# Attention update and gates of a fused language-model layer: operands of small VectorE instructions moved to PSUM, two small steps moved to GpSimd

## The chip, the core and the metric

One NeuronCore of a Trainium2 chip runs the whole kernel as one program. The metric is the device time of one execution in microseconds, as a median over repeated runs. Engines are named as in the profile: PE is TensorE, DVE is VectorE, ACT is ScalarE, POOL is GpSimd, SP is SyncE.

## The reference

32 sequences of 256 tokens pick rows of a table of 1250 rows of 128 numbers. Each row goes through a normalisation, a chunked attention with decay, a second normalisation and a mixture of experts. What matters here, cut to its core:

```
h = pe[ids]                                             # 32 x 256 x 128
q, k, v = split(layernorm(h) @ W + b)                   # chunks of 2 tokens along the sequence
att = (q @ k.T) * inv_sqrt_h * Dsub                     # inside a chunk
att = att / maximum(abs(att.sum(axis=1)), 1.0)[:, None, :]
out = att @ v + (q @ state) * gq                        # state: decayed sum of k.T v of the chunks before
h = h + out
x = layernorm(h)
top_p = two largest of softmax(x @ Wg), divided by their sum     # Wg: 128 x 8
for i in range(2):
    w_in = x * top_p[..., i:i + 1]
    y += sum over 8 experts of gelu(w_in @ W1[e] + b1[e]) @ W2[e]  # 128 -> 512 -> 128
    y += b2.sum(0)
h = h + y
```

## The kernel before

The 8192 tokens are worked in 16 blocks of 512 tokens, that is two sequences, or four tiles of 128 tokens. Each block has a front (gather, attention, normalisation, gates) and an expert part (FFN). The front of block b+1 runs on all engines between the chunks of the FFN of block b, so that the engines' queues hold both. `run_blocks` (line 240) writes out two blocks at the start and two at the end and loops over the twelve between; the last block has no front to run.

The FFN has 32 chunks of 128 hidden units. For each chunk `hidden` (PE) multiplies w1 with x into one of four PSUM banks `z`, in three passes of a reduced-precision format (lines 746 to 748, high and low parts); `scale` (DVE, line 633) multiplies `z` with both gates of every token, which lie spread over the partitions in `gate_all` (named w_raw in the trace, whose memory they use), into `zs`, 1024 wide; `gelus` (ACT, line 439) makes `g`; `add` (POOL, line 348) adds the two gates' halves into `s` (tab_room in the trace); `mix` (PE, line 841) multiplies with w2 into an accumulator, eight chunks later (LAG). For every fourth chunk `mix` uses three passes as well; then ACT makes the high part `s_hi` and DVE the low part `s_lo` (line 546, `s_low`), a subtraction with both operands in SBUF. `zs`, `g` and the banks `z` have four buffers each, so `hidden` of chunk c+4 waits for `scale` of chunk c.

Where a step of the front stands among the chunks is set by hand, in the tables POOL_AT, DVE_AT, ACT_AT and PE_AT (lines 64 to 69). Every engine works its queue in order. On DVE, for the front of block a:

- `att_seq` (line 553, after chunks 5 and 6, one call per sequence): the scores of a sequence lie in PSUM, in the bank `even` or `odd`. Two reductions (`tensor_tensor_reduce`, line 558) multiply the two diagonal 128x128 pieces with `within`, store them as `att_in` in SBUF and sum them into `att_sum`. Then line 560 multiplies all 384 columns with `between` into `att`.
- `att_norm` (line 562, after chunk 7): `att_abs` is the larger of the sum and its negative (line 564), `att_den` the larger of that and 1 (line 567), `att_rden` its reciprocal, all 128x4; then four updates (line 574), 128x128 each: `att` = `att_in` times `att_rden` plus `att`.
- `finish` (chunk 10, the output of block a-2), `residual` (`h_mid`, chunk 11), `statistics` (12), `moments` (13), `shift` (line 538, chunk 15: minus the mean times `rstd`, 128x4), `x_lo` (line 546, chunk 19).
- `top_two` (line 587, chunk 21): four `max` out of the logits in `odd`, then `top_rel`, the difference of the two largest to the largest (line 591, 128x8).
- `gates` (line 594, chunk 23): `top_sum`, `top_rsum`, `gate` (lines 598, 600, 607).

POOL holds `rstd_of` (line 334, a sum and a power, after its chunk 12) and `exps` (line 340, e to the power of `top_rel`, after chunk 20), the additions and the gathers (`gather`, after chunks 2, 4, 6 and 8). ACT holds `normalise` (line 411, chunk 14, waits for the shift) and `x_high` (line 417, chunk 17), whose second copy is `xT`. PE holds the turns (transposes) of q and k, the scores, `y_turn` of the block before (line 778, chunk 10, into the bank `even`), `attend` (line 783, chunk 11, waits for all four updates), `x_turn` (chunk 19), `logit` (22) and `gate_turn` (26).

The update that the change touches:

```python
for n in range(TILES):
    here = att[:, n // 2, diagonal(n)]
    dve.wait_ge(att_between, a * SEQS + (n // 2 + 1))
    dve.scalar_tensor_tensor(out=here, in0=att_in[:, n, :], scalar=att_rden[:, n:n + 1], in1=here,
                             op0=ALU.mult, op1=ALU.add).then_inc(att_ok, 1)
```

Of the kernel before, what the change touches and what calls it, by code (L numbers as in the profile page):

```python
# [37 lines left out]
ALU = mybir.AluOpType  # L38
# [3 lines left out]
P = 128  # L42
# [3 lines left out]
TILES = BLK // P  # L46
SEQS = BLK // SEQ
EXPERTS = 8
# [16 lines left out]
DVE_AT = {"att0": 5, "att1": 6, "att2": 7, "out": 10, "h_mid": 11, "stats": 12, "moments": 13, "shift": 15,  # L65
# [40 lines left out]
def build(nc, tok, pe, w_qkv, b_qkv, w_gate, w1, b1, w2, b2, between_d, within_d, ident_d, out, table_d, gate_d):  # L106
# [9 lines left out]
    with ctx:  # L116
# [5 lines left out]
        def sem(name):  # L122
# [18 lines left out]
        minus_half = sb("minus_half", [P, tab_tiles])  # L141
        warm = sb("warm", [P, TILES])
        eps = sb("eps", [P, tab_tiles])
        euler = sb("euler", [P, TILES, TOPK])
# [18 lines left out]
        rstd = sb("rstd", [P, TILES])  # L163
        minus_shift = sb("minus_shift", [P, TILES])
# [3 lines left out]
        att_in = sb("att_in", [P, TILES, P])  # L168
        att = sb("att", [P, SEQS, SCORE_W])
        att_sum = sb("att_sum", [P, TILES])  # L170
        att_abs = sb("att_abs", [P, TILES])
        att_den = sb("att_den", [P, TILES])
        att_rden = sb("att_rden", [P, TILES])
# [5 lines left out]
        top_rel = sb("top_rel", [P, TILES, TOPK])  # L179
        top_exp = sb("top_exp", [P, TILES, TOPK])  # L180
        top_sum = sb("top_sum", [P, TILES])
        top_rsum = sb("top_rsum", [P, TILES])
# [21 lines left out]


# [17 lines left out]
        stats_ok, moments_ok, var_eps_ok, rstd_ok, shift_ok, normed = (  # L223
            sem(n) for n in ("stats_ok", "moments_ok", "var_eps_ok", "rstd_ok", "shift_ok", "normed"))
        q_psum, q_ok, k_psum, k_ok = (sem(n) for n in ("q_psum", "q_ok", "k_psum", "k_ok"))
        scores, att_in_ok, att_abs_ok, att_den_ok, att_rden_ok, att_between, att_ok = (
            sem(n) for n in ("scores", "att_in_ok", "att_abs_ok", "att_den_ok", "att_rden_ok", "att_between", "att_ok"))
# [90 lines left out]
        def _(pool):  # L318
# [41 lines left out]
            pool.wait_ge(pool_consts, 3)  # L360
# [13 lines left out]
            rstd_of(moments_ok, var_eps_ok, rstd_ok, 0)  # L374
            exps(0)
# [7 lines left out]
            def body(b, par, rows_left=True, front_left=True):  # L383
                for c in range(CHUNKS):
# [16 lines left out]
        def _(act):  # L401
# [50 lines left out]
            act.wait_ge(pool_consts, 3)  # L452
# [69 lines left out]
        def _(dve):  # L522
# [440 lines left out]
```

## Time and profile before

| what | us |
|---|---|
| median of 3 runs (lowest, highest) | 991.14 (990.49, 991.2) |
| the profiled execution, its own time | 990.74 |
| its span | 988.9 |
| busy in the span: PE | 914.2 |
| DVE | 936.0 |
| POOL | 789.5 |
| ACT | 710.0 |

The granted PE clock is 0.985 of full speed over the span. Busy time is what the profiler recorded between an instruction's start and end. It includes time in which an instruction that has started waits for its operands' path, so a row's spread (its smallest, median and largest duration) says more than its mean. Matmuls overlap and their ends are modelled, so PE's own pace is read from the starts of its rows. In a row that merges several instructions (x4) the time is from the first one's start to the last one's end.

### The profile page before, as it was taken

To read this page: it belongs to the slowest core of one execution; us is meant where nothing else is said; L and a number is where in the kernel's file an instruction comes from. 1 tells how busy PE (TensorE), PEld (TensorE's weight loads), DVE (VectorE), ACT (ScalarE), POOL (GpSimd) and SP (SyncE) were. 2 spreads that over 40 slices of the span, in tenths; PEclk is the share of its full clock that TensorE was granted. 3 is DMA by queue.
4 is the path that set the end of the run, shared out by engine and by line. 5 is a ranking of instruction groups with operands and counts; after the bars stand their busy time and mean duration, and the time that the engine had idled before them with its cause. 6 is when DMAs were issued, how large, how long until landed. Compare 5 with 4: busy or idle time off the path is not lost.

```text
span 988.9 us, 13829 instructions
## 1 busy us (share of the span) xinstructions
PE 914.2 (92%) x3502; PEld 602.6 (61%) x3502; DVE 936.0 (95%) x1293; ACT 710.0 (72%) x820; POOL 789.5 (80%) x653
## 2 busy tenths in 40 slices
PE   6598999899998998989999898998999899899998
PEld 5365656566565665656566565665666566566664
DVE  4689999999999999999999999999999999999996
ACT  2466868586786867778586786867778586787885
POOL 3567978788887887978788887887878788886995
PEclk9989999999999999999999999999999999999999
DMA  8710110101011010100101011010100101000000
GB/s 234 151 43 1 43 32 22 54 23 32 22 33 42 21 53 0 47 27 21 53 21 32 21 33 41 21 53 1 52 21 21 53 21 34 19 21 12 22 12 11
DMA packets 29116, 36.60 MB, mean 37 GB/s; under 512 B 10349, under 2 KB 20593, under 8 KB 29090
## 3 DMA queue, kind: packets, MB, share of 16 engines
q1 hardware_dynamic: 24162, 20.30, 7.3%
q0 software_dynamic: 4928, 15.99, 6.0%
q8 instruction: 11, 0.18, 0.1%
q14 instruction: 15, 0.12, 0.0%
HBM read 29.47 MB, written 6.82 MB: 37 GB/s over the span
## 4 chain that ended last, share of the span: by engine, by line
DVE 38%; PE 31%; issue 17%; ACT 8%; DMA 3%; POOL 2%; DVEq 1%; ACTq 0%; POOLq 0%
DVE zs L633 23%; PE acc L841 12%; ACT g L439 5%; DVE s_lo L546 5%; PE z L746 4%; PE z L748 4%; PE z L747 4%; DMA w_raw<-gate_by_token 2%; DVE att_abs L564 1%; DVE att L574 1%; DVE stats L525 1%; ACT xn L414 1%; PE even L753 1%; PE acc L746 1%; DVE h_mid L581 1%
## 5 line engine op out<-in xcount | busy, mean ns | idle before, releaser
L348 POOL TENSOR_TENSOR tab_room<-g 128x512 f32<-128x512 f32 x512 | 665.7, 1319 | 130.1 <-ACT g L439 123.0
L439 ACT ACTIVATE g<-zs,cols 128x1024 f32<-128x1024 f32 x512 | 576.8, 1146 | 237.4 <-DVE zs L633 228.7
L633 DVE TENSOR_TENSOR zs<-z,w_raw 128x1024 f32<-128x1024 f32 x512 | 602.3, 1210 | 14.5 <-PE z L748 6.2
L841 PE MATMUL acc<-tab_room,w_sb 128*128 128x512 f32 x768 | 395.3, 597 | 0.0
L746 PE MATMUL z<-x_hi,w_hi 128*128 128x512 f32 x512 | 311.7, 609 | 18.1 <-DVE zs L633 17.2
L748 PE MATMUL z<-x_hi,w_lo 128*128 128x512 f32 x512 | 204.9, 400 | 0.0
L747 PE MATMUL z<-x_lo,w_hi 128*128 128x512 f32 x512 | 204.1, 399 | 0.0
L841 PEld LDWEIGHTS acc<-tab_room,w_sb 128*128 128x128 f32 x768 | 146.3, 191 | 35.8 <-issue 1.9
L746 PEld LDWEIGHTS z<-x_hi,w_hi 128*128 128x128 f32 x512 | 98.2, 192 | 105.7 <-DVE zs L633 66.1
L546 DVE TENSOR_TENSOR s_lo<-tab_room,s_hi 128x512 fp32r<-128x512 f32 x128 | 140.4, 1097 | 0.2 <-ACT s_hi L405 0.2
L747 PEld LDWEIGHTS z<-x_lo,w_hi 128*128 128x128 f32 x512 | 98.7, 193 | 55.7 <-issue 50.7
L748 PEld LDWEIGHTS z<-x_hi,w_lo 128*128 128x128 f32 x512 | 97.7, 191 | 23.0
L405 ACT ACTIVATE s_hi<-tab_room 128x512 fp32r<-128x512 f32 x128 | 78.9, 616 | 0.0
L330 POOL DMA_INDIRECT rows<-row_q_k_v_by_id,ids_now x60 | 62.5, 1042 | 10.0 <-issue 6.2
L746 PE MATMUL acc<-s_hi,w_hi 128*128 128x512 f32 x128 | 52.8, 412 | 10.5 <-DVE s_lo L546 10.5
L748 PE MATMUL acc<-s_hi,w_lo 128*128 128x512 f32 x128 | 50.1, 392 | 0.0
L747 PE MATMUL acc<-s_lo,w_hi 128*128 128x512 f32 x128 | 50.1, 392 | 0.0
L574 DVE SCALAR_TENSOR_TENSOR att<-att_in,att_rden,att 128x128 f32<-128x128 f32 x64 | 43.6, 740 | 0.9 <-DVE att_rden L569 0.4
L746 PEld LDWEIGHTS acc<-s_hi,w_hi 128*128 128x128 f32 x128 | 24.0, 188 | 21.8 <-DVE s_lo L546 16.6
L342 POOL TENSOR_TENSOR top_exp<-euler,top_rel 128x8 f32<-128x8 f32 x16 | 27.3, 1704 | 8.2 <-DVE top_rel L591 7.0
L414 ACT ACTIVATE xn<-h_mid,minus_shift,rstd 128x128 f32<-128x128 f32 x64 | 26.4, 483 | 3.2 <-DVE minus_shift L541 3.2
L564 DVE SCALAR_TENSOR_TENSOR att_abs<-att_sum 128x4 f32<-128x4 f32 x16 | 28.7, 1792 | 0.0
(108 smaller groups left out, 588.8 us busy)
## 6 DMA issues: line engine op xcount, KB each, us to landing
w_raw<-gate_by_token SPq DMA_DIRECT2D x15, 512.0 KB, 3.7
out_h<-w_raw SPq DMA_DIRECT2D x16, 256.0 KB, 3.5
row_q_k_v_by_id<-tab_room SPq DMA_DIRECT2D x5, 448.0 KB
w_raw<-in_L_ffn_W SPq DMA_DIRECT2D x1, 2048.0 KB, 8.5
rows<-row_q_k_v_by_id,ids_now POOLq DMA_INDIRECT x60, 3.5
tab_room<-in_L_tok_pe SPq DMA_DIRECT2D x2, 280.0 KB
row_q_k_v_by_id<-tab_room SPq DMA_DIRECT2D x5, 52.0 KB
gate_by_token<-gate_rows SPq DMA_DIRECT2D x15, 4.0 KB
```

Source lines behind the costliest of these rows:

```text
L330: pool.indirect_dma_start(out=dst, out_offset=None, in_=table, in_offset=bass.IndirectOffsetOnAxis(ap=ids_now[:, t:t + 1], axis=0)).then_i ...
L348: pool.tensor_tensor(s[:, c % SBUFS, :], g[:, c % ZBUFS, 0, :], g[:, c % ZBUFS, 1, :], ALU.add).then_inc(s_ok, 1)
L405: act.activation(dst, src, ACT.Copy).then_inc(done, 1)
L439: act.activation(g[:, c % ZBUFS], zs[:, c % ZBUFS], ACT.Gelu, bias=b1_col[:, c:c + 1]).then_inc(g_ok, 1)
L546: dve.tensor_tensor(dst, full, hi.bitcast(F32), ALU.subtract).then_inc(done, 1)
L564: dve.scalar_tensor_tensor(out=att_abs[:], in0=att_sum[:], scalar=-1.0, in1=att_sum[:], op0=ALU.mult, op1=ALU.max).then_inc(att_abs_ok, 1)
L574: dve.scalar_tensor_tensor(out=here, in0=att_in[:, n, :], scalar=att_rden[:, n:n + 1], in1=here, op0=ALU.mult, op1=ALU.add).then_inc(att_o ...
L633: dve.tensor_tensor(zs[:, c % ZBUFS], both, gate_all[:, par], ALU.mult).then_inc(zs_ok, 1)
L746: te.matmul(psum, w_hi, m_hi, start=start, stop=False)
L747: te.matmul(psum, w_hi, m_lo, start=False, stop=False)
L748: return te.matmul(psum, w_lo, m_hi, start=False, stop=stop)
L841: mm = te.matmul(acc[par][:], w2_sb[:, c, :], s[:, c % SBUFS, :], **ends)
```

## The change

Three things are changed.

The attention update: the product with `between` is made first, then the two reductions write their result back into the PSUM bank that they read. The small quantities are kept in PSUM as well, in columns of the bank `odd` behind the scores: the negative of the sum, the denominator (the larger of sum, 1 and the negative) and its reciprocal. Each of the four updates takes the inner part out of PSUM.

The gates: `top_sum` and `top_rsum` lie in `odd` behind the logits. `top_exp` of the largest is 1 always, so POOL writes that constant once, and the power is taken for the second largest alone (4 columns in place of 8).

POOL: the shift is made there behind `rstd`, as two multiplications, and the difference of the two largest logits ahead of the power. Two constants more are set at the start. With the banks in use for longer, PE's turn of y waits for the second update (in place of the first product), and its first turn of k for the gates (in place of `top_rel`).

```diff
-DVE_AT = {"att0": 5, "att1": 6, "att2": 7, "out": 10, "h_mid": 11, "stats": 12, "moments": 13, "shift": 15,
+DVE_AT = {"att0": 5, "att1": 6, "att2": 7, "out": 10, "h_mid": 11, "stats": 12, "moments": 13,
...
+        att_neg, att_den, att_rden = (odd[:, SCORE_W + n * TILES:SCORE_W + (n + 1) * TILES] for n in range(3))
+        top_sum, top_rsum = (odd[:, n * TILES:(n + 1) * TILES] for n in (EXPERTS, EXPERTS + 1))
...
+            def shift_of(a):
+                pool.tensor_tensor(minus_mean[:], mean_var[:, :, 0], minus_one[:], ALU.mult).then_inc(minus_mean_ok, 1)
+                pool.wait_ge(minus_mean_ok, a + 1)
+                pool.wait_ge(rstd_ok, a + 1)
+                pool.tensor_tensor(minus_shift[:], minus_mean[:], rstd[:], ALU.mult).then_inc(shift_ok, 1)
+
             def exps(a):
+                pool.wait_ge(top_ok, a * TILES + TILES)
+                pool.tensor_tensor(top_rel[:], top[:, :, 1], top[:, :, 0], ALU.subtract).then_inc(top_rel_ok, 1)
                 pool.wait_ge(top_rel_ok, a + 1)
-                pool.tensor_tensor(top_exp[:], euler[:], top_rel[:], ALU.pow).then_inc(top_exp_ok, 1)
+                pool.tensor_tensor(top_exp[:, 1], euler[:], top_rel[:], ALU.pow).then_inc(top_exp_ok, 1)
...
-            def shift(a):
-
-                dve.wait_ge(rstd_ok, a + 1)
-                dve.scalar_tensor_tensor(out=minus_shift[:], in0=mean_var[:, :, 0], scalar=-1.0, in1=rstd[:],
-                                         op0=ALU.mult, op1=ALU.mult).then_inc(shift_ok, 1)
-
...
+                dve.tensor_tensor(att[:, r, :], bank[:, 0:SCORE_W], between[:], ALU.mult).then_inc(att_between, 1)
+                dve.wait_ge(att_between, a * SEQS + (r + 1))
                 for n in (2 * r, 2 * r + 1):
-                    dve.tensor_tensor_reduce(att_in[:, n, :], bank[:, diagonal(n)], within[:], 1.0, 0.0,
+                    dve.tensor_tensor_reduce(bank[:, diagonal(n)], bank[:, diagonal(n)], within[:], 1.0, 0.0,
                                              ALU.mult, ALU.add, att_sum[:, n:n + 1]).then_inc(att_in_ok, 1)
-                dve.tensor_tensor(att[:, r, :], bank[:, 0:SCORE_W], between[:], ALU.mult).then_inc(att_between, 1)
 
             def att_norm(a):
                 dve.wait_ge(att_in_ok, a * TILES + TILES)
-                dve.scalar_tensor_tensor(out=att_abs[:], in0=att_sum[:], scalar=-1.0, in1=att_sum[:],
-                                         op0=ALU.mult, op1=ALU.max).then_inc(att_abs_ok, 1)
-                dve.wait_ge(att_abs_ok, a + 1)
-                dve.tensor_scalar(att_den[:], att_abs[:], 1.0, None, ALU.max).then_inc(att_den_ok, 1)
+                dve.tensor_scalar(att_neg, att_sum[:], -1.0, None, ALU.mult).then_inc(att_neg_ok, 1)
+                dve.wait_ge(att_neg_ok, a + 1)
+                dve.scalar_tensor_tensor(out=att_den, in0=att_sum[:], scalar=1.0, in1=att_neg,
+                                         op0=ALU.max, op1=ALU.max).then_inc(att_den_ok, 1)
                 dve.wait_ge(att_den_ok, a + 1)
-                dve.reciprocal(att_rden[:], att_den[:]).then_inc(att_rden_ok, 1)
+                dve.reciprocal(att_rden, att_den).then_inc(att_rden_ok, 1)
                 dve.wait_ge(att_rden_ok, a + 1)
                 for n in range(TILES):
-                    here = att[:, n // 2, diagonal(n)]
-                    dve.wait_ge(att_between, a * SEQS + (n // 2 + 1))
-                    dve.scalar_tensor_tensor(out=here, in0=att_in[:, n, :], scalar=att_rden[:, n:n + 1], in1=here,
+                    here, inner = att[:, n // 2, diagonal(n)], (even, odd)[n // 2][:, diagonal(n)]
+                    dve.scalar_tensor_tensor(out=here, in0=inner, scalar=att_rden[:, n:n + 1], in1=here,
                                              op0=ALU.mult, op1=ALU.add).then_inc(att_ok, 1)
...
                     dve.max(top[:, t, :], odd[:, t * EXPERTS:(t + 1) * EXPERTS]).then_inc(top_ok, 1)
-                dve.wait_ge(top_ok, a * TILES + TILES)
-                dve.tensor_tensor(top_rel[:], top[:, :, 0:TOPK], top[:, :, 0:1].broadcast_to([P, TILES, TOPK]),
-                                  ALU.subtract).then_inc(top_rel_ok, 1)
...
-                dve.tensor_tensor(top_sum[:], top_exp[:, :, 0], top_exp[:, :, 1], ALU.add).then_inc(top_sum_ok, 1)
+                dve.tensor_scalar(top_sum, top_exp[:, 1], 1.0, None, ALU.add).then_inc(top_sum_ok, 1)
                 dve.wait_ge(top_sum_ok, a + 1)
-                dve.reciprocal(top_rsum[:], top_sum[:]).then_inc(top_rsum_ok, 1)
+                dve.reciprocal(top_rsum, top_sum).then_inc(top_rsum_ok, 1)
...
-                    te.wait_ge(top_rel_ok, a)
+                    te.wait_ge(gate_ok, a)
...
-                            y_turn(b - 1, att_between, a * SEQS + 1)
+                            y_turn(b - 1, att_ok, a * TILES + 2)
```

On DVE the first sequence's part of `att_seq` in the loop (ISA rows are the reductions, with a row of their own for the sum that each leaves), before:

```order
L558 ISA att_in,att_sum<-even,within 128x128
L558 ISA att_sum 128x1
L558 ISA att_in,att_sum<-even,within 128x128
L558 ISA att_sum 128x1
L560 TENSOR_TENSOR att<-even,between 128x384
```

and now:

```order
L562 TENSOR_TENSOR att<-even,between 128x384
L565 ISA even,att_sum<-even,within 128x128
L565 ISA att_sum 128x1
L565 ISA even,att_sum<-even,within 128x128
L565 ISA att_sum 128x1
```

The product has moved ahead of the reductions, and these write into the bank `even` itself. `att_norm` on DVE, before:

```order
L563 ISA
L564 SCALAR_TENSOR_TENSOR att_abs<-att_sum 128x4
L566 REGISTER_ALU
L567 TENSOR_SCALAR att_den<-att_abs 128x4
L569 RECIPROCAL att_rden<-att_den 128x4
L574 SCALAR_TENSOR_TENSOR att<-att_in,att_rden,att 128x128 x4
```

and now (the small quantities are columns of `odd`; the ISA and REGISTER_ALU rows set up waits):

```order
L569 ISA
L570 TENSOR_SCALAR odd<-att_sum 128x4
L571 REGISTER_ALU
L572 SCALAR_TENSOR_TENSOR odd<-att_sum,odd 128x4
L575 RECIPROCAL odd<-odd 128x4
L579 SCALAR_TENSOR_TENSOR att<-even,odd,att 128x128 x2
L579 SCALAR_TENSOR_TENSOR att<-odd,att 128x128 x2
```

The count of instructions is the same; every one but the negation reads an operand out of PSUM. On POOL, behind the addition of chunk 12 in the loop, there are now two instructions more ahead of the next addition:

```order
L355 TENSOR_TENSOR tab_room<-g 128x512
L334 ISA
L335 TENSOR_TENSOR var_eps<-mean_var,eps 128x4
L337 TENSOR_TENSOR rstd<-var_eps,minus_half 128x4
L340 TENSOR_TENSOR minus_mean<-mean_var,minus_one 128x4
L343 TENSOR_TENSOR minus_shift<-minus_mean,rstd 128x4
L352 REGISTER_ALU
L355 TENSOR_TENSOR tab_room<-g 128x512
```

`minus_mean` and `minus_shift` have come from DVE, where one instruction made the shift.

## Rows read from the trace of the kernel before

**Rows 1.** Windows: us, then busy time of PE, PEld, DVE, ACT, POOL (instructions), PE clock, DMA, GB/s.

```profile
513.00:572.00 59.00, 55.18 (x214) 36.13 (x213) 57.97 (x78) 43.57 (x50) 48.64 (x41) 1.00 0.11 31
```

**Rows 2.** Timeline of DVE, one period: start us, us, engine, line, operation, count [idle before].

```profile
533.95 2.10 DVE L564 SCALAR_TENSOR_TENSOR att_abs<-att_sum 128x4 f32<-128x4 f32 x1
536.08 0.17 DVE L567 TENSOR_SCALAR att_den<-att_abs 128x4 f32<-128x4 f32 x1
...
536.50 2.89 DVE L574 SCALAR_TENSOR_TENSOR att<-att_in,att_rden,att 128x128 f32<-128x128 f32 x4
539.32 1.21 DVE L633 TENSOR_TENSOR zs<-z,w_raw 128x1024 f32<-128x1024 f32 x1
...
553.20 0.55 DVE L541 SCALAR_TENSOR_TENSOR minus_shift<-mean_var,rstd 128x4 f32<-128x4 f32 x1
...
559.55 0.69 DVE L546 TENSOR_TENSOR x_lo<-even,x_hi 128x512 fp32r<-128x512 f32 x1 [0.63 <-ACT xT L420]
...
563.93 0.96 DVE L591 TENSOR_TENSOR top_rel<-top 128x8 f32<-128x8 f32 x1
...
567.08 0.81 DVE L598 TENSOR_TENSOR top_sum<-top_exp 128x4 f32<-128x4 f32 x1
...
569.04 1.21 DVE L633 TENSOR_TENSOR zs<-z,w_raw 128x1024 f32<-128x1024 f32 x1
...
592.98 2.12 DVE L564 SCALAR_TENSOR_TENSOR att_abs<-att_sum 128x4 f32<-128x4 f32 x1
```

**Rows 3.** Instructions by tile: count, duration in ns (minimum/median/maximum), first and last start.

```profile
L564 DVE SCALAR_TENSOR_TENSOR att_abs<-att_sum x16: 153/2094/2115, 23.8 to 888.1; 128x4 f32<-128x4 f32 x16
L574 DVE SCALAR_TENSOR_TENSOR att<-att_in,att_rden,att x64: 336/340/2115, 24.7 to 891.1; 128x128 f32<-128x128 f32 x64
L546 DVE TENSOR_TENSOR s_lo<-tab_room,s_hi x128: 674/1035/3602, 55.5 to 978.0; 128x512 fp32r<-128x512 f32 x128
L546 DVE TENSOR_TENSOR x_lo<-even,x_hi x16: 691/692/693, 36.7 to 911.1; 128x512 fp32r<-128x512 f32 x16
L560 DVE TENSOR_TENSOR att<-even,between x16: 546/547/554, 22.4 to 884.5; 128x384 f32<-128x384 f32 x16
```

**Rows 4.** Waits: engine, tile, line <- what it waited for: us in total, times, longest.

```profile
PEld z L746 <- DVE zs L633: 66.1, 135, 1.7
```

**Rows 5.** Timelines of DVE and of POOL, first block, then one period of the loop.

```profile
72.62 3.60 DVE L546 TENSOR_TENSOR s_lo<-tab_room,s_hi 128x512 fp32r<-128x512 f32 x1
...
70.67 4.99 POOL L348 TENSOR_TENSOR tab_room<-g 128x512 f32<-128x512 f32 x4
...
533.49 2.53 POOL L348 TENSOR_TENSOR tab_room<-g 128x512 f32<-128x512 f32 x2
...
551.12 0.20 POOL L336 TENSOR_TENSOR var_eps<-mean_var,eps 128x4 f32<-128x4 f32 x1 [1.43 <-DVE mean_var L536]
551.40 1.05 POOL L338 TENSOR_TENSOR rstd<-var_eps,minus_half 128x4 f32<-128x4 f32 x1
...
564.97 1.65 POOL L342 TENSOR_TENSOR top_exp<-euler,top_rel 128x8 f32<-128x8 f32 x1
```

**Rows 6.** Chain of waits, loop and last block: start us, us, what.

```profile
503.05 0.81 PE odd L804 x8
...
520.96 0.44 PE even L753 x4
...
527.88 0.43 PE even L774 x2
...
948.57 0.23 PE z L746
...
954.62 0.23 PE z L746
```

**Rows 7.** Timeline of PE around the attended product.

```profile
539.45 0.49 PE L788 MATMUL odd<-rows,att 128*128 128x128 f32 x2 [0.65 <-DVE att L574]
...
540.81 0.48 PE L746 MATMUL z<-x_hi,w_hi 128*128 128x512 f32 x1
```

More of the change, by code:

```diff
@@ L141, in build @@
         minus_half = sb("minus_half", [P, tab_tiles])
+        minus_one = sb("minus_one", [P, TILES])
         warm = sb("warm", [P, TILES])
         eps = sb("eps", [P, tab_tiles])
-        euler = sb("euler", [P, TILES, TOPK])
+        euler = sb("euler", [P, TILES])
         tab_room = sb("tab_room", [P, tab_tiles * TAB_W])
@@ L163, in build @@
         rstd = sb("rstd", [P, TILES])
+        minus_mean = sb("minus_mean", [P, TILES])
         minus_shift = sb("minus_shift", [P, TILES])
@@ L167, in build @@
         kT = sb("kT", [P, BLK])
-        att_in = sb("att_in", [P, TILES, P])
         att = sb("att", [P, SEQS, SCORE_W])
         att_sum = sb("att_sum", [P, TILES])
-        att_abs = sb("att_abs", [P, TILES])
-        att_den = sb("att_den", [P, TILES])
-        att_rden = sb("att_rden", [P, TILES])
         h_mid = sb("h_mid", [P, 2, TILES, D])
@@ L178, in build @@
         top = sb("top", [P, TILES, 8])
[L179 to L182, printed above, removed]
+        top_rel = sb("top_rel", [P, TILES])
+        top_exp = sb("top_exp", [P, TOPK, TILES])
         gate = sb("gate", [P, TOPK, TILES])
@@ L222, in build @@
                              "row_xT_psum", "row_xT_ok", "v_psum", "v_ok"))
-        stats_ok, moments_ok, var_eps_ok, rstd_ok, shift_ok, normed = (
-            sem(n) for n in ("stats_ok", "moments_ok", "var_eps_ok", "rstd_ok", "shift_ok", "normed"))
+        stats_ok, moments_ok, var_eps_ok, rstd_ok, minus_mean_ok, shift_ok, normed = (
+            sem(n) for n in ("stats_ok", "moments_ok", "var_eps_ok", "rstd_ok", "minus_mean_ok", "shift_ok", "normed"))
         q_psum, q_ok, k_psum, k_ok = (sem(n) for n in ("q_psum", "q_ok", "k_psum", "k_ok"))
-        scores, att_in_ok, att_abs_ok, att_den_ok, att_rden_ok, att_between, att_ok = (
-            sem(n) for n in ("scores", "att_in_ok", "att_abs_ok", "att_den_ok", "att_rden_ok", "att_between", "att_ok"))
+        scores, att_in_ok, att_neg_ok, att_den_ok, att_rden_ok, att_between, att_ok = (
+            sem(n) for n in ("scores", "att_in_ok", "att_neg_ok", "att_den_ok", "att_rden_ok", "att_between", "att_ok"))
         attended, h_mid_ok = sem("attended"), sem("h_mid_ok")
@@ L359, in _ @@
             pool.memset(euler[:], float(np.e)).then_inc(pool_consts, 1)
-            pool.wait_ge(pool_consts, 3)
+            pool.memset(minus_one[:], -1.0).then_inc(pool_consts, 1)
+            pool.memset(top_exp[:, 0], 1.0).then_inc(pool_consts, 1)
+            pool.wait_ge(pool_consts, 5)
             pool.wait_ge(first_ids_in, 16)
@@ L374, in _ @@
             rstd_of(moments_ok, var_eps_ok, rstd_ok, 0)
+            shift_of(0)
             exps(0)
@@ L394, in body @@
                         rstd_of(moments_ok, var_eps_ok, rstd_ok, b + 1)
+                        shift_of(b + 1)
                     if front_left and c == POOL_AT["exp"]:
@@ L449, in s_high @@
                 round_off(s_hi[:, n % SPLIT_BUFS, :], s[:, c % SBUFS, :], s_hi_ok)
-            act.wait_ge(pool_consts, 3)
+            act.wait_ge(pool_consts, 5)
             act.activation(warm[:], eps[:, 0:TILES], ACT.Gelu).then_inc(warmed, 1)
@@ L606, in gates @@
                     dve.wait_ge(gate_rows_psum, a - 1)
-                dve.tensor_tensor(gate[:], top_exp[:].rearrange("p t k -> p k t"),
-                                  top_rsum[:].rearrange("p (o t) -> p o t", o=1).broadcast_to([P, TOPK, TILES]),
+                dve.tensor_tensor(gate[:], top_exp[:],
+                                  top_rsum.rearrange("p (o t) -> p o t", o=1).broadcast_to([P, TOPK, TILES]),
                                   ALU.mult).then_inc(gate_ok, 1)
@@ L690, in _ @@
             tab_late(range(TAB_EARLY, TAB_EARLY + 2))
-            shift(0)
             tab_late(range(TAB_EARLY + 2, tab_tiles))
@@ L726, in body @@
                         moments(moments_ok)
-                    if front_left and c == DVE_AT["shift"]:
-                        shift(a)
                     if front_left and c == DVE_AT["x_lo"]:
```

## The prediction

> **What bounds the kernel now.** I read the busy shares first, then one period of the loop. In a window of one block's length VectorE (DVE) is busy 57.97 of 59.00 us, TensorE (PE) 55.18 and POOL 48.64 [rows 1]. That alone doesn't tell which of DVE and PE sets the pace, because a busy PE need not be a PE at its peak: its matmuls overlap, and their ends are modelled. The DVE row by row shows the period: the instruction that begins the attention update starts at 533.95 and again at 592.98, so a block takes 59.03 us [rows 2]; the last one starts at 888.1 [rows 3], six periods of 59.03 after 533.95, so the pace is steady. In that period DVE has one gap worth naming, 0.63 us ahead of `x_lo` [rows 2]. PE in turn waits for DVE's `zs` 135 times, 66.1 us in all, at most 1.7 us at a time [rows 4]. DVE sets the period.
>
> Why DVE is that full is the second thing to see. `att_abs` handles 4 elements per lane and takes between 153 and 2115 ns, median 2094; the update `att` takes 336 at best and 2115 at worst; `s_lo` 674 to 3602. All of these read two operands from SBUF. `x_lo` (PSUM and SBUF, four times the elements) takes 691 to 693, and the 128x384 product with a PSUM operand 546 to 554, in all 16 blocks [rows 3]. What the slow ones wait for shows on POOL: `att_abs` runs from 533.95 to 536.05 while two POOL additions run from 533.49 to 536.02 [rows 2, 5]. It ends when they end. In the first block an `s_lo` that starts at 72.62 takes 3.60 us and ends at 76.22, after a run of four additions that ends at 75.66 [rows 5]. So an instruction with two SBUF operands waits for POOL, one with a PSUM operand doesn't. That is what the change works on.
>
> **The change part by part**, in DVE time per block.
>
> *Attention update.* Now 5.4 us, from 533.95 to the next `zs` at 539.32 [rows 2]. In its place come a one-operand negation (0.17, as `att_den` [rows 2]), a 128x4 maximum with a PSUM operand (0.15, the undisturbed minimum of `att_abs` [rows 3]), the reciprocal (taken as the negation, 0.17), about 0.03 us after each of them for the semaphore (536.05 to 536.08 [rows 2]), and four updates with `inner` and the pointer scalar in PSUM. An update with those operands is not in the trace. Undisturbed in SBUF it takes 0.34, of which 0.07 overlaps with the next (539.39 against 539.32 [rows 2]), so 0.27 each; the smallest it could be by elements is a third of the 0.55 product, 0.18 [rows 3], and the largest 0.34 with no overlap. I take 0.27, 1.1 for four, since the count of elements is the same. Sum 1.7, saved 3.7 (3.4 to 4.0).
>
> *Order of the product.* The between-chunk product now runs ahead of the two reductions, and DVE waits for it, because the reductions overwrite the bank. A wait costs the lost overlap and the semaphore, 0.07 + 0.03: twice per block, 0.2 us added. Writing the reduction's result to PSUM I cost at nothing, up to 0.07 each as an end.
>
> *Shift.* Leaves DVE, where it holds 0.47 us (553.20 to the next row's start, 0.55 less overlap [rows 2]). I book nothing for it. Behind it on DVE is the 0.63 us gap ahead of `x_lo`, which ends with ScalarE's copy `xT`; ScalarE's chain runs through the normalisation and three GELUs behind the `zs` instructions, and DVE arriving 0.47 earlier waits 0.47 longer. If another chain sets that gap, up to 0.47 is gained.
>
> *Logit difference.* Leaves DVE: 0.96 less overlap, 0.88 saved [rows 2].
>
> *Gates.* From 567.08 to 569.04, 1.96 us [rows 2]. Then a one-operand addition, a reciprocal and a product with a PSUM operand, 0.17 each as above, and 0.06 for two semaphores: 0.6, saved 1.35. Against that stands POOL: the power starts at 564.97 right behind an addition and takes 1.65 on 8 elements [rows 5]. It now handles 4 elements, as `rstd` does in about 1.05, after a difference of about 0.2 [rows 5], so it ends near 566.3; DVE, 0.88 earlier, comes at 566.2. I take 0.2 of waiting, leaving 1.15.
>
> The sum is 3.7 - 0.2 + 0.88 + 1.15 = 5.5 us, and DVE's period falls from 59.0 to 53.5.
>
> *What is late next: PE.* In the last block, which has no front, PE runs without a gap: four chunks of the FFN take 6.05 us (948.57 to 954.62 [rows 6]), a block of 32 chunks 48.4. A front adds four turns of 0.44 (q, k, y, x), two scores of 0.65 (0.43 and, for half the columns, 0.22) and the logits of 0.81 [rows 6], the attended product of 1.36 (539.45 to 540.81 [rows 7]) and some 0.2 for the gates' transpose, half a turn: 5.4. PE's period can't fall below 53.8, so it stops 5.2 of the 5.5 us. Two engines within 0.3 us of each other, coupled by four `z` buffers, don't both run full; I add one wait of PE for `zs` of the mean size, 66.1 / 135 = 0.5 [rows 4] (ends: none, and the longest, 1.7). **Period 54.3**, ends 53.8 and 55.5.
>
> *New waits.* The y turn (PE, chunk 10) now waits for the second update, because the even bank is in use until then. Behind it in PE's queue stand the turn, `hidden` of chunk 11 and the attended product. DVE has the `z` of chunks 8 to 10 in hand, three `zs` of 1.14, and the turn and `hidden` take 0.44 + 0.70, so the wait is covered while PE leads by three chunks; with the lead gone it costs the time between the fourth buffer's release and the second update, about 1.1 us, which is inside the upper end. PE's wait ahead of the k turn changes in the first block alone, where the gates are due anyway.
>
> *POOL.* Three small instructions of about 0.2 come (var_eps, of that size, takes 0.20), the power loses 0.6. POOL stays near 49 us a block of 54.3, so I cost it at nothing; the cover is 5 us of POOL idle time per block, and if it fails it is the second rival. In the prologue the shift on POOL adds some 0.3 us ahead of ScalarE's normalisation and the halved power takes as much away.
>
> *Total.* Between the first update in the loop and the last lie 14 periods: 14 x (59.0 - 54.3) = 66 us. The first block, partly held by PE, and the gates behind the last update give 3 more (0 to 4.7). 990.74, the profiled execution's own time, less 69 is **922 us**; the median of the runs is 0.4 above that execution, which changes nothing at this size. The ends of the period give 913 and 939.
>
> On the cost of a PSUM operand: the rows have 692 ns for `x_lo` and 674 for the fastest `s_lo`, the same work without a PSUM operand, so 0.02 us [rows 3]. The Trainium skill (Perfetto Trace Analysis, Optimizing Scalar/DVE Operations) gives a VectorE access to PSUM some 65 ns more overhead than one to SBUF; for the 14 instructions per block that gain a PSUM operand that is an estimate of 0.9 us, and the sum by it would be some 8 us later, near 930. The row speaks against it, and the sum above goes by the row.
>
> **The rivals.**
> - *POOL comes late.* Shift, difference and power sit behind POOL's additions, and POOL has less idle time in a shorter period. One addition more (1.3 us) ahead of the gates and some 0.4 ahead of `xT` make the period 56: 14 x 3.0 + 2 = 44, **946 us**. For it: the power starts right behind an addition already now. Against: 5 us of idle time.
> - *PSUM operands don't spare the update*, since it still reads and writes `att` in SBUF: the first update and `gate` keep their wait, 1.8 + 0.8 us, period 56.3, **951 us**. Against: the 546 to 554 ns of a product with the same mix.
> - *Slower: `s_lo` waits for POOL's runs.* It keeps two SBUF operands, eight times a block, median 1.04 us [rows 3]. With POOL denser its runs of additions get longer, and the 3.60 us of block 0 [rows 5] becomes common. From 1.04 + 5.5 / 8 = 1.73 us on, all is given back; four of eight at 3.60 make the period 53.5 + 10 = 63.5, **1054 us**. Against: 3.60 is the longest of 128, and the last block, which PE paces, lies among them. The Trainium skill (SBUF — State Buffer, Who interferes with whom) has the loser blocked for the winner's one instruction. By that rule `s_lo` could not pass 0.67 + 1.3 = 2.0 us; the 3.60 here is longer, so the rival is priced by the row.
> - *The change doesn't act*: the period is set by a loop through PE and ScalarE, DVE's time just fills it, **991 us**. Against: DVE has no gap to fill.
>
> **How the numbers follow.** Forecast (913 to 939) 0.69; POOL late 0.15; PSUM no help 0.08; `s_lo` 0.05; no effect 0.03. The range takes in the forecast's ends and the first rival, 912 to 946, and leaves out 0.16. A measurement tells a change of 0.2%, 2 us: faster 0.92, the same 0.03, slower 0.05.
>
> **What would show it.** In the changed profile the period between attention updates near 54.3; that stretch of DVE 1.7 us instead of 5.4, each update near 0.34 without a tail; PE issuing nearly without gaps; the gap ahead of `x_lo` about 1.1; `s_lo` still near 1.04. The prediction is wrong in its steps if the update's rows still spread to 2 us, if `s_lo`'s median moves by more than 0.3, or if DVE idles for `top_exp` by more than 0.5 a block.

## The result and the profile after

The changed kernel takes 933.94 us (median of 4 runs, 932.14 to 934.68) against 990.82 us (988.88 to 991.2) for the kernel before on the same chip: a ratio of 0.943 (95% interval 0.941 to 0.945), 56.9 us less. The forecast was 922 us in a range of 912 to 946.

The profiled execution took 934.59 us, its span is 932.8. First the page's busy times (engine, us, share, instructions), then the window of one block, from the first attention instruction to the same one of the next block:

```profile
PE 896.6 (96%) x3502; PEld 603.7 (65%) x3502; DVE 889.1 (95%) x1261; ACT 710.0 (76%) x820; POOL 795.4 (85%) x703
```

```profile
500.52:555.43 54.91, 54.19 (x214) 36.53 (x213) 54.27 (x77) 43.61 (x50) 49.26 (x44) 1.00 0.11 34
```

The block takes 54.91 us where it took 59.0 [rows 1], and between the first update in the loop and the last, 14 periods fill 769.56 us, 54.97 each. In the kernel before the same 14 filled 825.99 us, 59.00 each. The difference of 56.4 us is all of the gain; the two profiled executions are 56.2 us apart.

One period of VectorE, from its timeline; it answers to [rows 2]:

```profile
504.88 0.16 DVE L570 TENSOR_SCALAR odd<-att_sum 128x4 f32<-128x4 f32 x1
505.08 0.17 DVE L572 SCALAR_TENSOR_TENSOR odd<-att_sum,odd 128x4 f32<-128x4 f32 x1
505.28 0.19 DVE L575 RECIPROCAL odd<-odd 128x4 f32<-128x4 f32 x1
505.50 0.62 DVE L579 SCALAR_TENSOR_TENSOR att<-even,odd,att 128x128 f32<-128x128 f32 x2
506.04 0.61 DVE L579 SCALAR_TENSOR_TENSOR att<-odd,att 128x128 f32<-128x128 f32 x2
506.56 1.21 DVE L635 TENSOR_TENSOR zs<-z,w_raw 128x1024 f32<-128x1024 f32 x1
507.69 1.94 DVE L551 TENSOR_TENSOR s_lo<-tab_room,s_hi 128x512 fp32r<-128x512 f32 x1
...
515.27 1.45 DVE L551 TENSOR_TENSOR s_lo<-tab_room,s_hi 128x512 fp32r<-128x512 f32 x1
...
518.84 0.37 DVE L547 BATCH_NORM_AGGREGATE mean_var<-stats 128x2 f32<-128x6 f32 x4
...
522.49 1.60 DVE L551 TENSOR_TENSOR s_lo<-tab_room,s_hi 128x512 fp32r<-128x512 f32 x1
...
527.68 0.69 DVE L551 TENSOR_TENSOR x_lo<-even,x_hi 128x512 fp32r<-128x512 f32 x1 [0.20 <-ACT xT L431]
...
534.30 0.17 DVE L600 TENSOR_SCALAR odd<-top_exp 128x4 f32<-128x4 f32 x1
534.50 0.19 DVE L602 RECIPROCAL odd<-odd 128x4 f32<-128x4 f32 x1
534.72 0.16 DVE L609 TENSOR_TENSOR gate<-top_exp,odd 128x8 f32<-128x8 f32 x1
...
536.03 1.31 DVE L551 TENSOR_TENSOR s_lo<-tab_room,s_hi 128x512 fp32r<-128x512 f32 x1
...
559.79 0.15 DVE L570 TENSOR_SCALAR odd<-att_sum 128x4 f32<-128x4 f32 x1
```

The update's stretch is 1.68 us (504.88 to 506.56) where it was 5.4 [rows 2], and the gates' instructions no longer wait. But the `s_lo` behind the update now takes 1.94 us and the one behind the gates 1.31. What the first of them waits for shows on POOL:

```profile
506.79 0.97 POOL L329 DMA_INDIRECT rows<-row_q_k_v_by_id,ids_now  x1 [0.16 <-issue]
507.78 1.29 POOL L355 TENSOR_TENSOR tab_room<-g 128x512 f32<-128x512 f32 x1
```

It starts just before the gather ends, and ends at 509.63, 0.56 us after the addition has ended. This holds throughout: 123 of the 128 `s_lo` of the changed kernel take more than 0.75 us, and every one of them ends 0.55 or 0.56 us after the end of an instruction of POOL. In the kernel before it was 80 of 128, with the same 0.55 or 0.56.

For the period of [rows 2] the timeline of before has for the same places:

```profile
540.45 0.68 DVE L546 TENSOR_TENSOR s_lo<-tab_room,s_hi 128x512 fp32r<-128x512 f32 x1
...
546.77 1.78 DVE L546 TENSOR_TENSOR s_lo<-tab_room,s_hi 128x512 fp32r<-128x512 f32 x1
...
550.67 0.37 DVE L536 BATCH_NORM_AGGREGATE mean_var<-stats 128x2 f32<-128x6 f32 x4
...
554.80 0.72 DVE L546 TENSOR_TENSOR s_lo<-tab_room,s_hi 128x512 fp32r<-128x512 f32 x1
...
570.17 0.71 DVE L546 TENSOR_TENSOR s_lo<-tab_room,s_hi 128x512 fp32r<-128x512 f32 x1
```

With these starts the period can be cut at four marks that both kernels have, which tells where each microsecond went:

| stretch of VectorE | before | after | difference, and what makes it |
|---|---|---|---|
| start of the update to `mean_var` | 16.72 | 13.96 | -2.76: update -3.7, the `s_lo` behind it +1.26, the next `s_lo` -0.33 |
| `mean_var` to `x_lo` | 8.88 | 8.84 | -0.04: shift -0.47, gap -0.43, `s_lo` +0.88 |
| `x_lo` to the gates' end | 9.49 | 7.21 | -2.28: logit difference and gates |
| gates' end to the next update | 23.94 | 24.90 | +0.96: the `s_lo` behind the gates +0.60, the two `att_seq` +0.32 |
| sum | 59.03 | 54.91 | -4.12 |

Instructions by tile (count, ns as minimum/median/maximum), the answers to [rows 3], and with them the two instructions that now write PSUM:

```profile
L579 DVE SCALAR_TENSOR_TENSOR att<-even,odd,att x32: 345/351/356, 23.3 to 835.1; 128x128 f32<-128x128 f32 x32
...
L551 DVE TENSOR_TENSOR s_lo<-tab_room,s_hi x128: 681/1295/3599, 55.7 to 922.1; 128x512 fp32r<-128x512 f32 x128
...
L565 DVE CUSTOM_DVE_ANT_0 even<-even,within x32: 299/316/334, 21.0 to 830.6; 128x128 f32<-128x128 f32 x32
...
L565 DVE DVE_READ_ACCUMULATOR2_ANT att_sum<- x64: 140/142/145, 21.2 to 833.0; 128x1 f32 x64
```

The update's spread is gone (345 to 356 ns). `s_lo`'s median rose from 1035 to 1295 ns. The reductions' medians were 278 and, for the sum that they leave, 76 ns before; with their result in PSUM they are 316 and 142. Waits (total us, times, longest), the answer to [rows 4], and the new wait of y's turn:

```profile
PEld z L745 <- DVE zs L635: 28.4, 54, 1.5
```

PE waits for `zs` 54 times instead of 135. The turn of y waited for the second update 9 times, 2.2 us in all.

### The profile page after: what moved, and what is told of

It is laid out like the page before. It is cut to its first block, busy times and chain, and to the rows that moved or that the text cites. A ratio compares the mean times of both kernels' runs of the same rounds, so it can differ in the third digit from the quotient of the medians.

```text
span 932.8 us, 13847 instructions
## 1 busy us (share of the span) xinstructions
PE 896.6 (96%) x3502; PEld 603.7 (65%) x3502; DVE 889.1 (95%) x1261; ACT 710.0 (76%) x820; POOL 795.4 (85%) x703
## 4 chain that ended last, share of the span: by engine, by line
PE 59%; DVE 26%; issue 11%; POOL 1%; DMA 1%; DVEq 1%; ACT 0%; POOLq 0%; ACTq 0%
PE acc L840 23%; DVE zs L635 15%; PE z L745 9%; PE z L747 8%; PE z L746 8%; DVE s_lo L551 3%; PE acc L747 2%; PE acc L746 2%; PE acc L745 2%; PE even L752 1%; PE odd L803 1%; DVE att L562 1%; DVE stats L536 1%; DVE w_lo L551 1%; DVE att L579 1%
## 5 line engine op out<-in xcount | busy, mean ns | idle before, releaser
L355 POOL TENSOR_TENSOR tab_room<-g 128x512 f32<-128x512 f32 x512 | 673.8, 1336 | 66.7 <-ACT g L450 59.5
L635 DVE TENSOR_TENSOR zs<-z,w_raw 128x1024 f32<-128x1024 f32 x512 | 602.1, 1212 | 13.4 <-PE z L747 8.5
L551 DVE TENSOR_TENSOR s_lo<-tab_room,s_hi 128x512 fp32r<-128x512 f32 x128 | 175.3, 1369 | 0.7 <-ACT s_hi L416 0.4
L745 PEld LDWEIGHTS z<-x_hi,w_hi 128*128 128x128 f32 x512 | 97.7, 191 | 90.2 <-issue 55.2
L746 PEld LDWEIGHTS acc<-s_lo,w_hi 128*128 128x128 f32 x128 | 24.1, 188 | 6.1 <-issue 0.5
L747 PEld LDWEIGHTS acc<-s_hi,w_lo 128*128 128x128 f32 x128 | 24.0, 188 | 5.4
L335 POOL TENSOR_TENSOR var_eps<-mean_var,eps 128x4 f32<-128x4 f32 x17 | 3.4, 202 | 25.3 <-DVE mean_var L547 25.3
```

Of the source, the lines that this page charges most:

```text
L355: pool.tensor_tensor(s[:, c % SBUFS, :], g[:, c % ZBUFS, 0, :], g[:, c % ZBUFS, 1, :], ALU.add).then_inc(s_ok, 1)
L551: dve.tensor_tensor(dst, full, hi.bitcast(F32), ALU.subtract).then_inc(done, 1)
L635: dve.tensor_tensor(zs[:, c % ZBUFS], both, gate_all[:, par], ALU.mult).then_inc(zs_ok, 1)
L745: te.matmul(psum, w_hi, m_hi, start=start, stop=False)
L746: te.matmul(psum, w_hi, m_lo, start=False, stop=False)
L747: return te.matmul(psum, w_lo, m_hi, start=False, stop=stop)
```

## The experiments

Two theories stood at the start. S: VectorE still sets the period, and its time includes `s_lo`'s waits for POOL, which came back where the update no longer waits. P: PE with its coupling to VectorE sets 55.0 us, and what `s_lo` waits is filling. The ratios below are to the kernel before, timed beside each run.

### The parts alone

`e1_attention_only` is the kernel before with the new attention update alone, `e2_gates_and_pool_only` the changed kernel with the old update, `e3_shift_on_vector` the changed kernel with the shift back on VectorE:

```diff
# e3
-"moments": 13,
+"moments": 13, "shift": 15,
...
-                        shift_of(b + 1)
...
+                    if front_left and c == DVE_AT["shift"]:
+                        shift(a)
```

> The kernel before with the attention part of the change alone. Two theories of the changed kernel. Theory S: DVE still sets its period (54.9 to 55.1 us), because the edits took 6.5 us from DVE and longer waits of s_lo (mean 1.37 us in place of 1.10, eight a block) gave 2.2 back. Theory P: PE with its coupling to DVE sets 55.0, and s_lo's longer waits only fill time in which DVE would idle. Here the attention part takes 5.37 - 1.68 from DVE and adds 2 x 0.16 for the product's new place: 3.4 us a block. S: period 55.7 and 944 us if s_lo stays at 1.10, up to 57 and 962 if it grows here already. P: as the changed kernel's floor of 55.0 is near, 55.0 to 55.7 and 935 to 944, with s_lo not mattering.

> The changed kernel without the attention part: gates with an operand in PSUM, shift and logit difference on POOL. S: DVE loses 0.88 + 1.34 and, for the shift with the gap behind it, 0 (as predicted) to 0.9 us: period 56.8 to 55.9, 960 to 947 us with s_lo at 1.10; if POOL's three small instructions are what lengthens s_lo, s_lo's mean is near 1.37 here too and the time 975 or more. P says the same of DVE here, since the period lies above 55.

> The changed kernel with the shift back on DVE (two SBUF operands, chunk 15). The prediction booked 0 for the shift, since ScalarE's chain would make DVE wait as much longer ahead of x_lo: by that 934 us, within 3. By the changed trace, in which the gap ahead of x_lo shrank from 0.63 to 0.2, the shift is worth 0.5 to 0.9 us a block under S: 941 to 947 us. Under P DVE's 0.5 to 0.9 would be absorbed by s_lo's waits: 934 to 938.

Measured: 966.48 us (ratio 0.977, interval 0.975 to 0.978), 971.87 us (0.982, 0.9805 to 0.984) and 939.86 us (0.948, 0.946 to 0.951). In all three the periods alternate, because the loop's body holds two blocks: five times, at each turn of the loop, 1.5 to 2.2 us more pass (9.6 us in all in e1, 7.6 in e2 and in e3). Neither the kernel before nor the changed one has that cost. No expectation had it either, and all three times lie outside what was expected. The undisturbed period is 56.58 with the update alone, 57.30 with the rest alone, 54.90 with the shift on VectorE.

So the update alone saves 59.03 - 56.58 = 2.45 us a block, the rest 1.73, together 4.18 against 4.12 for both: in undisturbed periods the parts add up, and each has its own loss. In the kernels' times they don't: 23.2 and 17.8 us make 41 of the 57, and the 16 us that are missing are about the 17 us of the turns. With the update alone `mean_var` follows 13.94 us behind the update's start (522.30 and 536.24), as in the changed kernel, and the `s_lo` behind the update takes 1.93 on average; with the rest alone that one stays at 0.68 and the one behind the gates takes 1.28. Each `s_lo` grew with the cut directly ahead of it.

The shift is worth nothing in an undisturbed period (54.90 against 54.91). Where it is on VectorE, `x_lo` starts 8.88 us behind `mean_var`, as before; where it is on POOL, 8.84. Yet e3 is 5.9 us slower than the changed kernel. Its profiled execution took 943.81 us, 9.2 more than that of the changed kernel; 7.6 of them lie at the turns, the rest ahead of the first update of the loop. Its other executions took 935.68 to 940.05.

### The same subtraction, with and without an SBUF operand

`e4_s_lo_from_psum` makes `s_lo` ahead of the `zs` of its place and takes the bank `z` as second operand; it leaves out the true low part of s. `e5_s_lo_ahead` has it at the same place with the true operand. In both it waits for that bank first.

```diff
-                    scale(b, par, c)
                     if c - LO_LAG in SPLIT_CHUNKS:
                         s_low(b, c - LO_LAG)
...
+                    scale(b, par, c)
...
# e4: second operand z[zc % ZBUFS][:]; e5: s_hi[:, n % SPLIT_BUFS, :]
```

> The changed kernel with s_lo made ahead of the chunk's zs and subtracting the bank z of that chunk in place of s_hi; so the true low part of the split chunks is left out, and s_lo has one operand in PSUM. Theory S (DVE with the waits of s_lo sets the period): s_lo falls to 0.69 us, DVE loses 8 x 0.6 = 5 us, and PE's own 53.8 remains: period 53.8 to 54.3, 917 to 925 us. Theory P (PE with its coupling sets 55.0): 931 to 936 us.

> The control of the run before: s_lo ahead of the zs of its chunk, with s_hi as in the changed kernel. S: s_lo still waits for POOL, mean 1.2 to 1.5 us, period 54.5 to 56 and 927 to 948 us. P: 934 within 4, whatever s_lo's mean.

Measured: 919.21 us (0.928, 0.9265 to 0.930) and 1043.22 us (1.055, 1.052 to 1.057). The second is far outside of every expectation, and slower than the kernel before. The tile `s_lo` in the trace of e4, then of e5:

```profile
L628 DVE TENSOR_TENSOR s_lo<-tab_room,z x127: 674/687/690, 55.4 to 902.3; 128x512 fp32r<-128x512 f32 x127
```

```profile
L628 DVE TENSOR_TENSOR s_lo<-tab_room,s_hi x127: 791/1550/3912, 52.8 to 1023.6; 128x512 fp32r<-128x512 f32 x127
```

The two kernels differ in one operand. With PSUM 127 instances lie within 16 ns; with SBUF the same subtraction takes up to 3.9 us. All instances together take 87.0 us in e4 and 213.2 in e5, 126.2 more, and the kernel takes 124.0 more: nearly every microsecond of waiting is one of the kernel's. The period is 54.17 in e4 and 62.34 in e5. Against the changed kernel, e5 has 38 us more of `s_lo` (213.2 against 175.3) and 66 more of idle time ahead of it (66.9 against 0.7, 59.1 of it for ACT's `s_hi`), 104 of the 109 us between them. e4 has the same idle time (67.5), and is still 15 us faster than the changed kernel. This settles S against P: with `s_lo`'s waits gone the period falls below 54.9, and stops at 54.17, just above the 53.8 reckoned for PE.

### Fewer split chunks

Three kernels make fewer chunks in high and low parts, so their output is less exact: `e6_seven_split` seven at another spacing, `e10_seven_split_even` seven, `e12_six_split_even` six at the old one.

```diff
-SPLIT_CHUNKS = range(0, CHUNKS, 4)
# e6
+SPLIT_CHUNKS = range(0, CHUNKS, 5)
# e10
+SPLIT_CHUNKS = range(0, 28, 4)
# e12
+SPLIT_CHUNKS = range(4, 28, 4)
```

> The changed kernel with every fifth chunk split in place of every fourth: seven s_lo a block in place of eight, the eighth chunk goes to PE as an ordinary one (0.86 in place of 0.69 us). S: DVE loses 1.37 us a block (53.6), PE gains 0.17 (54.0), the period falls to 54.1 to 54.6 and the time to 921 to 928 us. P: PE's floor and with it the period rise by 0.17, 936 us.

> The changed kernel with seven split chunks (0, 4, ... 24), spaced as before, so without the stall of the earlier kernel with seven, in which chunk 30 and chunk 0 came too close for the two buffers. S: DVE loses one s_lo (1.04 at that place), PE gains 0.17: period 54.0 to 54.5, 920 to 927 us. P: 936 us.

> The changed kernel with six chunks split in place of eight (4, 8, ..., 24): two s_lo, two s_hi and two low products less in a block, so the output is less exact. The run with seven gave 926.7 us, with VectorE's idle time ahead of zs up from 13 to 26 us. If PE is now what bounds it, the second chunk taken out gives back PE's own share alone: 918 to 925 us, s_lo's idle time at none and VectorE waiting more for z (over 35 us). If VectorE with s_lo's waits still bounds it, a further 1.3 us in each of 16 blocks goes: 904 to 912 us.

e6 took 976.78 us (0.9865, 0.985 to 0.988) and tells nothing of the question: chunk 30 and chunk 0 of the next block stand so close that the two `s_hi` buffers are both in use, and ACT waits 64.9 us for PE to free one. Its `s_lo` hardly wait (median 692 ns), yet VectorE idles 59.5 us for `s_hi`.

e10 took 926.74 us (0.936, 0.934 to 0.938): 7 us faster than the changed kernel, as S says, and the fastest kernel here apart from e4. Its period is 54.30; VectorE's idle time ahead of `zs` has risen from 13.4 to 26.0 us, so PE is next.

e12 took 932.99 us (0.942, 0.939 to 0.944), outside both expectations, with less work than e10. Its first three periods in the loop are 54.26 to 54.27, then one of 55.23 comes, and the rest stay at 55.2 to 55.4. The windows of an early and of a late block (columns as in [rows 1]):

```profile
170.52:224.78 54.26, 54.26 (x213) 36.32 (x212) 50.75 (x74) 42.99 (x48) 48.28 (x44) 1.00 0.12 35
500.20:555.55 55.35, 54.55 (x213) 36.19 (x212) 53.65 (x75) 42.62 (x48) 48.58 (x44) 1.00 0.11 33
```

The early block is PE's: busy without a gap, with VectorE at 50.75. In the late one VectorE is busy 2.9 us longer with one instruction more in the window, and the clock is the same. What changed between them is again `s_lo`, and POOL shows why. VectorE, then POOL, in a late block of e12:

```profile
501.87 1.21 DVE L635 TENSOR_TENSOR zs<-z,w_raw 128x1024 f32<-128x1024 f32 x1
503.00 3.44 DVE L551 TENSOR_TENSOR s_lo<-tab_room,s_hi 128x512 fp32r<-128x512 f32 x1
```

```profile
503.39 2.50 POOL L355 TENSOR_TENSOR tab_room<-g 128x512 f32<-128x512 f32 x2
506.05 1.24 POOL L329 DMA_INDIRECT rows<-row_q_k_v_by_id,ids_now  x1 [0.16 <-issue]
```

The subtraction starts at 503.00 and ends at 506.44, 0.55 us after two additions of POOL have ended. The work taken out came back as a longer wait at one place.

### The length of POOL's instructions

```diff
# e8
-pool.tensor_tensor(s[...], g[..., 0, :], g[..., 1, :], ALU.add)
+pool.tensor_tensor(s[..., 0:h], g[..., 0, 0:h], g[..., 1, 0:h], ALU.add)
+pool.tensor_tensor(s[..., h:], g[..., 0, h:], g[..., 1, h:], ALU.add)
```

> The changed kernel with GpSimd's addition of each chunk made in two halves of 256 columns, so each of its instructions holds about half as long. Question: does s_lo wait for one GpSimd instruction, or for as many as stand behind one another? If for the one in flight: s_lo's mean falls from 1.37 to about 1.03 (the wait above its own 0.68 is halved), its longest stays under about 1.4, and DVE loses 128 x 0.34 = 44 us, of which PE's own bound leaves 15 to 20 to be gained: 914 to 922 us. If for the run of additions: the longest stays at 3 to 3.6, the mean at 1.3 to 1.45, and the time within 930 to 940 us, or above if two halves take GpSimd much longer than one whole (0.1 us more for each chunk would be 51 us of GpSimd, which is 85% busy).

Measured: 946.74 us (0.957, 0.955 to 0.959). The tile `s_lo` and POOL's additions (groups: busy us, mean ns, idle before) in e8:

```profile
L552 DVE TENSOR_TENSOR s_lo<-tab_room,s_hi x128: 683/876/1267, 57.1 to 935.0; 128x512 fp32r<-128x512 f32 x128
```

```profile
L356 POOL TENSOR_TENSOR tab_room<-g 128x256 f32<-128x256 f32 x512 | 407.6, 796 | 10.3 <-ACT g L451 5.0 <-POOL ids_now L321 3.3
L357 POOL TENSOR_TENSOR tab_room<-g 128x256 f32<-128x256 f32 x512 | 392.4, 766 | 0.0
```

The longest `s_lo` is 1.27, its own 0.68 and 0.59 of waiting, less than one half addition; the mean fell from 1.37 to 0.93 us. So here each of the 92 that wait gets in behind the one instruction under way, although the other half follows with no wait. The kernel gained nothing from it: the halves take 800.0 us in place of the whole additions' 673.8, POOL is busy 53.7 us in a window of 55, the period is 56.1, and VectorE idles instead for `xT` (24.5 us), `s_hi` (18.6) and `top_exp` (15.7). POOL has become the bound.

### Where `s_lo` stands

`e9_lo_lag5` makes each `s_lo` one chunk later. `e11_pairs` splits the chunks 0, 1, 8, 9, 16, 17, 24 and 25 and makes both `s_lo` of a pair behind one another.

```diff
# e9
-HI_LAG, LO_LAG = 2, 4
+HI_LAG, LO_LAG = 2, 5
# e11
+SPLIT_CHUNKS = [0, 1, 8, 9, 16, 17, 24, 25]
...
+                    if c - PAIR_LAG in SPLIT_CHUNKS[0::2]:
+                        s_low(b, c - PAIR_LAG)
+                        s_low(b, c - PAIR_LAG + 1)
```

> The changed kernel with every s_lo made one chunk later on VectorE (LO_LAG 5 in place of 4), so that none of them stands directly behind the updates, the shift's old place or the gates. If what VectorE is spared comes back at whichever two-SBUF instruction is next, wherever it stands: s_lo's mean stays 1.25 to 1.45 and the time 928 to 940 us. If only the four s_lo directly behind the shortened stretches pay, by their position: their extra 2.4 us in a block go, s_lo's mean falls to about 1.1, and the time to 918 to 925 us, where PE's work bounds it.

> The changed kernel with the eight split chunks in four pairs (0, 1, 8, 9, 16, 17, 24, 25) and both s_lo of a pair one behind the other. By the reading that a two-operand instruction waits for the end of POOL's additions and that the next one is then free (0.68 behind the updates before, 1.94 now that these wait for nothing), the first of a pair takes 1.3 to 2.0 us and the second 0.65 to 0.7: mean 1.0 to 1.3, DVE loses 0.5 to 3 us a block, 918 to 930 us. If every s_lo waits by itself the second takes as long as the first, mean 1.3 to 1.5, 932 to 945 us.

e9 took 943.61 us (0.953, 0.951 to 0.955) and e11 944.64 us (0.955, 0.953 to 0.957), both slower than expected. In both the time in `s_lo` fell (from 175.3 us in all to 156.5 in e9 and 154.7 in e11) and the period rose to 55.6. From VectorE's timeline of e9:

```profile
512.51 2.45 DVE L551 TENSOR_TENSOR s_lo<-tab_room,s_hi 128x512 fp32r<-128x512 f32 x1
...
522.57 0.37 DVE L547 BATCH_NORM_AGGREGATE mean_var<-stats 128x2 f32<-128x6 f32 x4
...
527.35 0.68 DVE L551 TENSOR_TENSOR s_lo<-tab_room,s_hi 128x512 fp32r<-128x512 f32 x1
...
531.41 0.69 DVE L551 TENSOR_TENSOR x_lo<-even,x_hi 128x512 fp32r<-128x512 f32 x1 [1.11 <-ACT xT L431]
...
534.26 1.22 DVE L635 TENSOR_TENSOR zs<-z,w_raw 128x1024 f32<-128x1024 f32 x1 [1.03 <-PE odd L803]
```

Two things are to be seen. The `s_lo` two `zs` behind the update waits as well, 2.45 us: to move it from the place directly behind the cut doesn't spare it. And the one ahead of `x_lo` does not wait here, but `x_lo` still starts 8.84 us behind `mean_var`; the gap ahead of it is 1.11 instead of 0.20. What ends that stretch is ScalarE's `xT`, whether or not VectorE waits in it. (Its length is not the same in every kernel: 8.32 us in e11, which has no `s_lo` there, 10.9 in e8, where POOL is late.) The further 1.03 us ahead of a `zs`, which ends with PE's logits, is new in both kernels, 17.4 and 16.7 us in all; why PE is late there was not settled. A second wait is new: PE's weight loads for `mix` of a split chunk wait for `s_lo` itself, 30.6 us in e9 and 24.2 in e11, against 2.3 in the changed kernel. So both runs also changed how far `s_lo` runs ahead of PE, and their times don't tell of its place on VectorE alone.

The pairs of e11 don't show a rule that the second is free. Behind the update the two take 1.9 to 2.0 and 0.68 us; in the next pair either the first or the second waits, in turn from block to block; in the third both do (1.36 and 1.78).

## Why the prediction came out as it did

The mechanism was right, but one term was missing from the sum. **Instructions with two SBUF operands wait for POOL here, the same with a PSUM operand don't**: the rows of the update show it, e4 against e5 for one operand of one subtraction, and every `s_lo` that takes longer than 0.75 us, before and after, ends 0.55 or 0.56 us behind an instruction of POOL. The time missed by 12 us: the period is 54.97, not 54.3 (14 x 0.67 = 9), and first block and tail gave nothing where 3 were reckoned. That the period missed by no more is partly luck: VectorE's own sum was 1.4 us too low, and the forecast had put the period 0.8 above it, for PE's floor and one wait of PE, and neither sets the period now. Step by step:

- **Attention update**: 1.7 us forecast, 1.68 measured; 3.7 saved.
- **Order of the product**: 0.2 forecast, 0.32 measured (`att_seq` of one sequence 1.04 us against 0.88). The wait was in the sum; the result's way into PSUM, booked at nothing, was not nothing: each reduction 38 ns and each sum 66 ns longer. The Trainium skill (Perfetto Trace Analysis, Optimizing Scalar/DVE Operations) has some 65 ns more for a VectorE access to PSUM than for one to SBUF. The 66 ns are close to that, but the sum's row itself writes SBUF (`att_sum`), so that it is the same cost is not shown. The updates, which read PSUM twice, went from 340 to 351 ns, and there the row of `x_lo` was the better guide.
- **Shift**: forecast at nothing, and in an undisturbed period that is what it gave, for the reason named: ScalarE's chain ends that stretch, 8.84 to 8.88 us behind `mean_var` in six kernels (before, the changed one, e1, e2, e3, e9). The gap was to grow to 1.1; it shrank to 0.20, because the `s_lo` inside the stretch took up 0.88 us of waiting. In e9, where that `s_lo` doesn't wait, the gap is 1.11. In the whole kernel e3 without this part is 5.9 us slower, mostly by the loop's turns, which the prediction did not have and whose cause is open.
- **Logit difference and gates**: 0.88 + 1.15 = 2.03 forecast, 2.28 measured; the 0.2 us of waiting for POOL's power did not come, no idle time stands ahead of the gates' first row.
- **`s_lo` unchanged: this step failed.** The prediction made no term for it, and named a median moved by more than 0.3 as what would prove it wrong; the median moved by 0.26, just short of it, and the mean by 0.27 (1.097 to 1.369). On the path that is 1.26 - 0.33 behind the update and 0.60 behind the gates, 1.5 us a block; the 0.88 ahead of `x_lo` cost nothing. VectorE's own sum was to be 53.5 and became 54.9, so VectorE, not PE, still sets the period.
- **PE next**: the floor of 53.8 plus 0.5 of coupling could not show in the changed kernel. With `s_lo` spared (e4) the period is 54.17 and the time 919 us, near the forecast's 54.3 and 922.
- **New waits, POOL**: y's turn 2.2 us in all; POOL busy 49.3 of 54.9 us. The rival "POOL comes late" did not happen in the changed kernel, but did in e8, where POOL is the bound, at 947 us.
- **First block and tail**: 3 forecast, none found. The first update of the loop starts at 64.62 where it started at 62.15, so the start lost 2.5 us, and the part behind the last update gained 2.1 (100.8 to 98.6). One place shows: an `s_lo` at 55.71 takes 3.49 us where its like took 1.54.
- **The slower rival** (`s_lo` waits for POOL's runs) named the instruction that did pay, at a larger size: the mean became 1.37 us where 1.73 was break-even. Its reason, longer runs of additions on a denser POOL, is not what the runs show: in e2, with POOL's new instructions and the old update, the `s_lo` behind the update stays at 0.68; in e1, with the new update and POOL's old program, it takes 1.93. What differs is whether a wait has just been cut ahead of it. e5 reached a mean of 1.68 and 1043 us, where the rival had 1054, but 66 of the 109 us that it lost against the changed kernel are idle time ahead of `s_lo`, which is not the rival's mechanism. The one-instruction rule of the Trainium skill (SBUF — State Buffer, Who interferes with whom), by which the loser is blocked for the winner's whole instruction, agrees with e8, where no wait reaches one half addition, and with the 1.94 behind the update; it doesn't hold for the 3.60 in the first block, which the changed kernel repeats, nor for e12's 3.44, which outlasts two additions.
- **PSUM operands don't spare the update**: this rival did not happen, the updates take 344 to 356 ns. Its own terms add up to a period of 56.1 us, not 56.3.

## What to carry to other kernels

When a wait for a shared path is taken off one instruction, look at the next instruction that needs that path, and put a term for it in the sum: here two of the `s_lo` took back 1.5 of the 6 us freed on the way. Give an instruction a PSUM operand where it costs no extra pass, and spend that on the instructions with the most instances first: the 128 `s_lo` still hold 175.3 us where 128 x 0.68 = 87 would do. When a stretch is ended by another engine's chain, measure it from mark to mark (`mean_var` to `x_lo`), not by the gap alone; waits inside it can eat the gap.

## What was not expected

- A subtraction moved ahead of one `zs` costs 109 us: e5 differs from the changed kernel in that alone.
- Less work was slower: e12 with six split chunks (932.99 us) behind e10 with seven (926.74), and one and the same program changed its rhythm in mid-run, from 54.27 to 55.3 us a block, at a granted clock of 1.00 in both windows.
- At which end of an instruction of POOL a waiting `s_lo` gets in is not settled. In the changed kernel 109 of 123 get in at the first, 12 (behind the update, 1.94) at the second and 2 at the third; in e12 the 10 at the same place in its later blocks, such as the one of 3.44, at the third. The 1.94 and the 3.44 both start shortly before a gather ends that two additions follow.
- The loop's turn costs 1.5 to 2.2 us in e1, e2 and e3 and nothing in the two kernels they stand between. In e1 VectorE waits there for ScalarE's `g` (2.0 to 2.4 us); in e2 and e3 it is idle for 0.6 to 1.1 us with nothing that the profile shows to wait for, and the `s_lo` behind takes up to 0.8 us longer. The cause stays open.
